# The weights are loaded as plain rows and spread over the partitions by TensorE

### What is the reference?

```python
# x (128, 128, 1024) f32; itok_B_0_7 (128,) i32 in 0..7; L0_cond_weights (8, 128, 128) f32
def reference(x, itok_B_0_7, L0_cond_weights):
    w = L0_cond_weights[itok_B_0_7]               # (B, C, D)
    out = jnp.einsum('bct,bcd->bdt', x, w)        # (B, D, T)
    return x + out
```

### What does the change do?

The weights are loaded once, [channel, subject, output channel], in one DMA. GpSimd builds a 0/1 matrix `spread`; TensorE multiplies the loaded weights by it, once for the even and once for the odd channels of the pairs, into PSUM buffer 0, which copies each channel's row to the partition of its pair in both halves. VectorE adds the unit matrix on the way from PSUM to the table and puts even output channels ahead of odd ones there. GpSimd then only copies 64 x 256 weights for a sample. The semaphores of free buffers start at a count, so the first turn of TensorE and GpSimd is a turn of their loops.

```diff
@@ -23,13 +26,13 @@
     turns = tiles // TILES_PER_TURN
     banks = times // BANK
     wide = 2 * mixed
-    assert channels == mixed == 2 * HALF and banks * BANK == times
+    flat = n_subjects * mixed
+    assert channels == mixed == 2 * HALF and banks * BANK == times and flat == times
     assert turns * TILES_PER_TURN == tiles and TILES_PER_TURN % SELECT_BUFS == 0
 
 
     x_rows = x.rearrange("b (q e) t -> (b q) (e t)", e=2)
     out_rows = out.rearrange("b (q e) t -> (b q) (e t)", e=2)
-    w_rows = weights.rearrange("n (q e) d -> q n (e d)", e=2)
 
     with ExitStack() as ctx:
         def sem(name):
@@ -37,17 +40,23 @@
 
         x_ring = ctx.enter_context(nc.sbuf_tensor("x_ring", [channels, TILES_PER_TURN, row], F32))
         out_ring = ctx.enter_context(nc.sbuf_tensor("out_ring", [channels, TILES_PER_TURN, row], F32))
+        loaded = ctx.enter_context(nc.sbuf_tensor("loaded", [channels, n_subjects, mixed], F32))
+
         table = ctx.enter_context(nc.sbuf_tensor("table", [channels, n_subjects, wide], F32))
         ones = ctx.enter_context(nc.sbuf_tensor("ones", [channels, wide], F32))
+        spread = ctx.enter_context(nc.sbuf_tensor("spread", [channels, wide], F32))
         unit = ctx.enter_context(nc.sbuf_tensor("unit", [channels, wide], F32))
         selected = ctx.enter_context(nc.sbuf_tensor("selected", [channels, SELECT_BUFS, wide], F32))
         subject_row = ctx.enter_context(nc.sbuf_tensor("subject_row", [1, samples], I32))
         products = ctx.enter_context(nc.psum_tensor("products", [mixed, PSUM_BUFS, 2, times], F32))
 
         subjects_loaded = sem("subjects_loaded")
-        table_loaded = sem("table_loaded")
+        weights_loaded = sem("weights_loaded")
         ones_ready = sem("ones_ready")
+        spread_ready = sem("spread_ready")
         unit_ready = sem("unit_ready")
+        weights_spread = sem("weights_spread")
+        table_ready = sem("table_ready")
         weights_selected = sem("weights_selected")
         x_loaded = [sem(f"x_loaded{s}") for s in range(TILES_PER_TURN)]
         stored = [sem(f"stored{s}") for s in range(TILES_PER_TURN)]
@@ -59,8 +68,7 @@
 
         @block.sync
         def _(sp):
-            for g in range(2):
-                sp.dma_start(table[g * HALF:(g + 1) * HALF], w_rows).then_inc(table_loaded, DMA)
+            sp.dma_start(loaded[:], weights.rearrange("n c d -> c n d")).then_inc(weights_loaded, DMA)
             for s in range(TILES_PER_TURN):
                 sp.dma_start(x_ring[:, s], x_rows[s * channels:(s + 1) * channels, :]).then_inc(x_loaded[s], DMA)
 
@@ -68,8 +76,8 @@
                 for s in range(TILES_PER_TURN):
                     tile = turn * TILES_PER_TURN + s
 
-                    sp.wait_ge(even_drained, 2 * tile + 2)
-                    sp.wait_ge(odd_drained, 2 * tile + 2)
+                    sp.wait_ge(even_drained, DRAINED_FREE + 2 * tile + 2)
+                    sp.wait_ge(odd_drained, DRAINED_FREE + 2 * tile + 2)
                     sp.dma_start(out_rows[bass.ds(tile * channels, channels), :],
                                  out_ring[:, s]).then_inc(stored[s], DMA)
                     if not last:
@@ -87,16 +95,21 @@
         def _(pool):
             nc.gpsimd.memset(ones[:], 1.0).then_inc(ones_ready, 1)
             pool.wait_ge(ones_ready, 1)
+
+            nc.gpsimd.affine_select(spread[:], ones[:], [[-1, 2], [0, 2], [-2, HALF]],
+                                    ALU.is_equal, 0.0, base=0, channel_multiplier=1).then_inc(spread_ready, 1)
+            pool.wait_ge(spread_ready, 1)
             for g in range(2):
                 part = slice(g * HALF, (g + 1) * HALF)
-
-                nc.gpsimd.affine_select(unit[part, :], ones[part, :], [[128, 2], [-128, 2], [-1, HALF]],
-                                        ALU.is_equal, 0.0, base=0, channel_multiplier=1).then_inc(unit_ready, 1)
-            pool.wait_ge(unit_ready, 2)
+                if g:
+                    pool.wait_ge(unit_ready, g)
+
+                nc.gpsimd.affine_select(unit[part, :], ones[part, :], [[1, 2], [-1, mixed]],
+                                        ALU.is_equal, 0.0, base=0, channel_multiplier=2).then_inc(unit_ready, 1)
             pool.wait_ge(subjects_loaded, DMA)
-            pool.wait_ge(table_loaded, 2 * DMA)
-
-            def go_round(turn, first=False):
+            pool.wait_ge(table_ready, 2)
+
+            with pool.Fori(0, turns) as turn:
                 for s in range(TILES_PER_TURN):
                     k = s % SELECT_BUFS
                     tile = turn * TILES_PER_TURN + s
@@ -104,32 +117,33 @@
                         part = slice(g * HALF, (g + 1) * HALF)
                         subject = pool.value_load(subject_row[0:1, bass.ds(2 * tile + g, 1)],
                                                   min_val=0, max_val=n_subjects - 1)
-                        if g == 0 and (not first or s >= SELECT_BUFS):
-
-                            pool.wait_ge(product_ready, tile - SELECT_BUFS + 1)
-                        picked = table[part, bass.ds(subject, 1), :].rearrange(
-                            "p n (e m b) -> p (n e) b m", e=2, b=2)
-                        nc.gpsimd.tensor_tensor(
-                            selected[part, k, :].rearrange("p (e b m) -> p e b m", e=2, b=2), picked,
-                            unit[part, :].rearrange("p (e b m) -> p e b m", e=2, b=2),
-                            ALU.add).then_inc(weights_selected, 1)
-
-            go_round(0, first=True)
-            with pool.Fori(1, turns) as turn:
-                go_round(turn)
+                        if g == 0:
+
+                            pool.wait_ge(product_ready, PRODUCT_FREE + tile - SELECT_BUFS + 1)
+                        nc.gpsimd.tensor_copy(selected[part, k:k + 1, :],
+                                              table[part, bass.ds(subject, 1), :]).then_inc(weights_selected, 1)
 
         @block.tensor
         def _(pe):
-            def go_round(turn, first=False):
+            pe.sem_inc(product_ready, PRODUCT_FREE)
+            pe.wait_ge(spread_ready, 1)
+            pe.wait_ge(weights_loaded, DMA)
+            for e in range(2):
+                for n in range(banks):
+                    cols = slice(n * BANK, (n + 1) * BANK)
+                    last = nc.tensor.matmul(products[:, 0, e, cols], spread[:, e * channels:(e + 1) * channels],
+                                            loaded[:].rearrange("c n d -> c (n d)")[:, cols], start=True, stop=True)
+                last.then_inc(weights_spread, 1)
+
+            with pe.Fori(0, turns) as turn:
                 for s in range(TILES_PER_TURN):
                     tile = turn * TILES_PER_TURN + s
                     k, b = s % SELECT_BUFS, s % PSUM_BUFS
                     pe.wait_ge(x_loaded[s], turn * DMA + DMA)
                     pe.wait_ge(weights_selected, 2 * tile + 2)
-                    if not first or s >= PSUM_BUFS:
-
-                        pe.wait_ge(even_drained, 2 * (tile - PSUM_BUFS) + 2)
-                        pe.wait_ge(odd_drained, 2 * (tile - PSUM_BUFS) + 2)
+
+                    pe.wait_ge(even_drained, DRAINED_FREE + 2 * (tile - PSUM_BUFS) + 2)
+                    pe.wait_ge(odd_drained, DRAINED_FREE + 2 * (tile - PSUM_BUFS) + 2)
                     for n in range(banks):
                         for e in range(2):
                             for g in range(2):
@@ -141,16 +155,23 @@
                                     start=(e == 0), stop=(e == 1))
                     last.then_inc(product_ready, 1)
 
-            go_round(0, first=True)
-            with pe.Fori(1, turns) as turn:
-                go_round(turn)
-
         @block.vector
         def _(dve):
+            dve.sem_inc(even_drained, DRAINED_FREE)
+            dve.wait_ge(unit_ready, 2)
+            for e in range(2):
+                dve.wait_ge(weights_spread, e + 1)
+                nc.vector.tensor_tensor(
+                    table[:, :, e * mixed:(e + 1) * mixed].rearrange("p n (b m) -> p n m b", b=2),
+                    products[:, 0, e, :].rearrange("p (n m b) -> p n m b", n=n_subjects, b=2),
+                    unit[:, e * mixed:(e + 1) * mixed].rearrange("p (m b) -> p m b", b=2).unsqueeze(1).to_broadcast(
+                        [channels, n_subjects, HALF, 2]),
+                    ALU.add).then_inc(table_ready, 1)
+
             def go_round(turn, first=False):
                 for s in range(TILES_PER_TURN):
                     tile = turn * TILES_PER_TURN + s
-                    dve.wait_ge(product_ready, tile + 1)
+                    dve.wait_ge(product_ready, PRODUCT_FREE + tile + 1)
                     if not first:
 
                         dve.wait_ge(stored[s], turn * DMA)
@@ -166,11 +187,12 @@
         @block.scalar
         def _(act):
             act.dma_start(subject_row[:], subjects.rearrange("(a b) -> a b", a=1)).then_inc(subjects_loaded, DMA)
+            act.sem_inc(odd_drained, DRAINED_FREE)
 
```

(2 more changed lines are left out.)

2 lines of the change are left out of this document (added).

### Where does the old version spend its time?

How to read it: one execution, slowest core, us unless ns; L and a number is a source line. 1 busy time by engine, 2 the same in 40 slices (tenths; PEclk the granted TensorE clock), 3 DMA queues, 4 the chain that set the end, 5 groups by cost and what they waited for, 6 DMA issues and landing times.

```text
span 329.2 us, 4043 instructions
## 1 busy us (share of the span) xinstructions
PE 236.5 (72%) x1024; PEld 107.3 (33%) x1024; DVE 156.3 (47%) x128; ACT 129.9 (39%) x129; POOL 95.1 (29%) x136
## 2 busy tenths in 40 slices
PE   0599999877677687686686786776776876866800
PEld 0244444333233233233233242332332332332300
DVE  0057767645535535435445445345355354454420
ACT  1045656534424424424334334334244244344320
POOL 1634434422323313223223223223232233230000
PEclk9999999999999999999999999999999999999975
DMA  7999999999999999999999999999999999999992
GB/s 148 409 426 419 427 422 428 429 423 426 427 426 428 428 427 426 426 427 427 429 429 424 428 426 426 428 429 426 425 427 425 428 430 426 427 425 427 427 430 101
DMA packets 19495, 135.33 MB, mean 411 GB/s; under 512 B 2081, under 2 KB 3106, under 8 KB 3106
## 3 DMA queue, kind: packets, MB, share of 16 engines
q1 hardware_dynamic: 19488, 135.27, 98.5%
q10 hardware_dynamic: 2, 0.00, 0.0%
HBM read 68.16 MB, written 67.11 MB: 411 GB/s over the span
## 4 chain that ended last, share of the span: by engine, by line
PE 65%; DVE 15%; DMA 9%; ACT 4%; issue 2%; DVEq 1%; POOLq 0%; SPq 0%; POOL 0%; ACTq 0%
PE products L137 65%; DVE out_ring L158 15%; DMA x_ring<-x 6%; ACT out_ring L178 4%; DMA table<-weights 2%; DVEq L34 1%; POOLq L105 0%; POOL selected L112 0%; SPq L63 0%; SPq L73 0%; ACTq L176 0%; POOLq L112 0%; SPq L77 0%; DVEq L163 0%; POOLq L97 0%
## 5 line engine op out<-in xcount | busy, mean ns | idle before, releaser
L137 PE MATMUL products<-x_ring,selected 64*128 64x512 f32 x1024 | 236.5, 604 | 76.5 <-DVE out_ring L158 48.2
L158 DVE COPY out_ring<-products 64x1024 f32<-64x1024 f32 x128 | 156.3, 1221 | 159.2 <-PE products L137 157.2
L178 ACT COPY out_ring<-products 64x1024 f32<-64x1024 f32 x128 | 128.6, 1005 | 183.7 <-PE products L137 182.1
L137 PEld LDWEIGHTS products<-x_ring,selected 64*128 64x128 f32 x1024 | 107.3, 189 | 204.8 <-issue 107.5
L112 POOL TENSOR_TENSOR selected<-table,unit 64x256 f32<-64x256 f32 x128 | 93.7, 732 | 199.4 <-PE products L137 153.3
L178 ACT ACT_TABLE_LOAD x1 | 1.3, 1283 | 1.4 <-PEq L192 1.4
L93 POOL TENSOR_SCALAR_AFFINE_SELECT unit<-ones 64x256 f32<-64x256 f32 x2 | 0.8, 412 | 0.1
L88 POOL MEMSET ones<- 128x256 f32 x1 | 0.3, 311 | 0.3 <-POOLq L192 0.3
L192 POOL MEMSET const-float32-0.0<- 128x1 f32 x1 | 0.1, 99 | 0.1
L192 POOL MEMSET const-float32-1.0<- 128x1 f32 x1 | 0.1, 98 | 0.0
L192 POOL MEMSET const-bfloat16-1.0<- 128x1 bf16 x1 | 0.1, 98 | 0.0
## 6 DMA issues: line engine op xcount, KB each, us to landing
x_ring<-x SPq DMA_DIRECT2D x64, 1024.0 KB, 26.9
out<-out_ring SPq DMA_DIRECT2D x64, 1024.0 KB, 26.5
table<-weights SPq DMA_DIRECT2D x2, 512.0 KB, 6.5
subject_row<-subjects ACTq DMA_DIRECT2D x1, 0.5 KB
```

The source lines that it names most:

```text
L137: last = nc.tensor.matmul(products[:, b, g, n * BANK:(n + 1) * BANK], selected[part, k, e * mixed:(e + 1) * mixed], x_ring[part, s, e * ti ...
L158: nc.vector.tensor_copy(out_ring[0:HALF, s, b * times:(b + 1) * times], products[b * HALF:(b + 1) * HALF, s % PSUM_BUFS, 0, :]).then_inc(e ...
L178: nc.scalar.copy(out_ring[HALF:channels, s, b * times:(b + 1) * times], products[b * HALF:(b + 1) * HALF, s % PSUM_BUFS, 1, :]).then_inc(o ...
```

### What were the times without the change?

| | before |
|---|---|
| time, median of 3 | 330.95 us |
| profiled execution: its time, its span | 331.55 us, 329.2 us |
| TensorE matmuls, busy | 236.5 us (72%) |
| VectorE, busy | 156.3 us (47%) |
| ScalarE, busy | 129.9 us (39%) |
| GpSimd, busy | 95.1 us (29%) |
| the DMA queue of SyncE | 135.27 MB, 98.5% of 16 engines' span |
| HBM read, written | 68.16 MB, 67.11 MB |

### What did the forecast say?

The prediction took the DMA queue to bound the kernel. 330.95 less 1.2 us for the weights, with the later start costing nothing, gave 329.8; a thin margin made the likeliest case 330.0 us, range 328.8 to 331.9.

### Did it help?

Change in run time: -0.47%.

The kernel after takes 329.27 us (median of 20 runs, 328.46 to 331.07) against 331.03 us (20 runs, 330.56 to 331.35): ratio 0.9953, 95% interval [0.9941, 0.9966], or 1.76 us less. The runs of before lie within 0.8 us, those of after within 2.6.

What follows compares the result with a forecast made beforehand.

Steps and rivals of the forecast that it cites:

- What bounds the kernel: Whole span: the DMA queue is full from about 3.3 to 322.5 us, moving 427 GB/s in the middle.
- The price of the weights: Queue's start: one of two weight transfers removed, 512-byte packets at 50 ns, 3.2 us instead of 4.4; -1.2 us, 0 to -2.2.
- The serial start: Before the first tile: weights land about 8.0, spreading delays the tile 5.8 us to 17.7, first store issued at 23.8.
- The clock stays up in the gap: TensorE between spreading and first tile: clock holds through a 3.7 us gap, so the tile takes 3.43 us.
- The stated rival: TensorE's gap: clock drops, first tile takes 6.4 us, queue dry for 2.7 us, time 332.4 us; slower had chance 0.17.
- Just no hole: Queue after the first loads: full until 26.1 us, store's packets start near 25.8, so the later start costs nothing.

### Why was the prediction right on the time and wrong in its steps?

The forecast was 330.0 us (328.8 to 331.9), and 329.27 was measured, faster as forecast. The main cause of the gain is that the weights no longer go to one half of the partitions at a time. One run shows it: the kernel before, with its two transfers, its 1.05 MB and its 1 KB packets kept, but each transfer spread over all 128 partitions (the table then holds wrong weights for some samples, at the same work), took 328.97 us against 330.96, 2.0 us less, while the whole change gave 1.76. The weights of that kernel landed at 6.43 us instead of 9.17. Up to 0.5 us of its gain may be the earlier start of its packets (1.98 us instead of 2.38), which no run took apart. The halved bytes, the cause that the forecast named, are the second one: by 24 us the wide transfers of all bytes had brought 2.4 us more of x than the kernel before, the half bytes in two half-partition transfers 2.3 us more, and the half bytes in one wide transfer, the kernel after, 3.8 us more.

- **What bounds the kernel: right.** The DMA queue runs at 427 GB/s in the middle of both kernels, so the end moves with what the queue loses at the start. The balance of the two profiles says it again: by 24 us the kernel after has loaded 3.8 us more of x, and from 24 to 31.5 us it loses 2.2 us (300 GB/s against 427).
- **The price of the weights, -1.2 us (0 to -2.2): wrong, and this is the step that failed.** It split a 1 KB packet's 69 ns into bytes and a fixed part, and gave the fixed part to each half-sized packet. But the 69 ns, a blend of packets at 46 ns until about 4.2 us and at some 86 ns after, were no property of the size. They came from the destination: with the same packets sent to all partitions one took 46 ns, and a 512-byte packet of the new load took 27, not the estimated 50. (Nor is the sum exact: 1.05 MB at 247 GB/s are 4.2 us, not 4.4, and 247 is near the top of the 218 to 249 GB/s read from 4 to 8 us.) The gain at the head of the queue was 3.8 us, also because the first packets of x, in line beside the table's, had taken 626 ns instead of 309, and because one issue instead of two started the queue some 0.4 us earlier. The Trainium skill, page "SBUF — State Buffer", section "Door 1: The DMA port swizzle", states that partitions 0 to 63 reach only 8 of the 16 DMA ports of SBUF, for some 218 GB/s. With that rule the trace of before agrees in the main: 218 to 249 GB/s from 4 to 8 us, where the wide transfers reach 386 to 429; its first 300 packets or so, at 46 ns, were faster than the rule has it.
- **The serial start, with the first store at 23.8 us: 23.79 measured, by luck, as errors cancelled.** The weights landed at 5.19 us, not 8.0. Of the terms behind, VectorE's second pass was put at 1.3 us and took 1.94, and from its end to the first product 2.7 us passed instead of 2.4. That made TensorE's gap 4.7 us instead of 3.7, and the first tile took 5.43 us instead of 3.43.
- **The clock stays up in the gap: wrong.** It held through the gap of 4.7 us but fell just behind it, as the first tile began, and read 0.50 of full speed (1.2 GHz) in the window of 18 to 19 us. The forecast had leaned on one fall, at the end of the kernel before, some 4.7 us after the last product; in the profiled execution of the kernel with the first turn written apart the clock fell 2.5 us after the last spreading product. With five idle products in the gap it stayed at 1.00 (2.4 GHz), the tile took 3.74 us and the kernel 328.28. So the low clock costs about 1.0 us. The stated rival was a drop of the clock, a store that is late by it, and a dry queue. The drop and the dry queue did come, but the store was not late against the forecast: the weights had landed 2.8 us earlier than reckoned, and that paid for the slow tile.
- **"Just no hole": wrong.** The loads began to run out at 24.0 us, not 26.1, as they had started so much earlier, and the store of 23.79 us came too late: its packets began at 24.6 us, 0.9 us behind the issue (the forecast had 2). How such a hole is paid is shown by the kernel before with a later first tile: with ten idle fills on GpSimd ahead of the first tile the first store left at 24.21 us instead of 20.95, still ahead of the end of the loads (27.5), and the time was unchanged (ratio 1.0007 [0.9997, 1.0016]); with 21 fills it left at 27.31, and the time was 333.52 us, 2.4 us more.
- **The loops instead of a first turn written apart: no part in it.** With the first turn apart again the kernel took 329.19 us, against 329.27.

Where the time went, then: 3.8 us won at the head of the queue, 2.2 us given back after 24 us, 1.5 left, with 1.76 measured. That the total fell into the range is in part luck: the head gained three times what was forecast, and the hole that was not forecast took more than half of it. Filling the gap of TensorE brought back 1.0 us (in its profile 0.6 us of the 2.2, at 335 GB/s instead of 300). The rest is put down to the spreading by TensorE and VectorE, which keeps the first store late whatever the clock; no run took that alone away.

### What carries over to other kernels?

Before a transfer's packets are priced, look at how many partitions it writes: halves written one after the other ran, but for their first packets, at half the queue's rate here and slowed what was next to them in the queue, and the same bytes written across all partitions were 2.0 us cheaper. Halving the bytes helped the head of the queue about as much. In a kernel that the queue bounds, work added ahead of the first tile is free for as long as loads are still queued when the first store is issued, and dear from then on: compare the store's issue with the end of the first loads. Here 3.3 us ahead of it cost nothing, and 1.0 us ahead (with TensorE's gap filled) was too late. And an earlier stream uses that slack up from the other side.

### What did the runs show of the hardware that was not expected?

- **A queue that has run dry, or nearly, is slow for some 5 us more.** After the dry half microsecond at 24 us the kernel after is busy at 205 to 311 GB/s from 26 to 31 us, its 8 KB packets taking 606 to 626 ns from 27.0 to 27.5 us instead of 309. The kernel before with 21 fills ahead of its first tile does the same from 30 to 35 us, and the kernel with idle products in the gap, whose queue did not run dry, still had 335 GB/s from 24 to 31.5 us. Where the first store left 3.3 us or more before the loads ran out (the kernel before with its weights sent to all partitions, and the one with ten fills) it does not appear. The packets take twice their time, as those of x did beside the half-partition transfers (626 ns); what makes them do so was not tried.
- **The times scatter with the clock.** Of the 20 runs of the kernel after, the nine with a mean granted clock of 0.968 to 0.969 have a median of 330.29 us, the eleven with 0.973 to 0.978 one of 328.81. In the profiled execution of the kernel with the first turn apart the clock was already at 0.50 as the first tile began and stayed there until about 20 us; in that of the kernel after it was down from about 16 to 19.5 us. The Trainium skill, page "TensorE: Matmul & The Clock Gate", Part 1, states that the number of slow products at a kernel's start varies from run to run; the scatter here agrees. That it reaches the end only through the late first store is argued from the spreads alone: the kernel before varies by 0.8 us, the kernel with the gap filled by 0.9 (4 runs), the kernel after by 2.6.
